# Moving three projection halves between TensorE's first three slots of a group

**Trace summary.** How to read it: one execution, slowest core, us unless ns; L and a number is a source line. 1 busy time by engine, 2 the same in 40 slices (tenths; PEclk the granted TensorE clock), 3 DMA queues, 4 the chain that set the end, 5 groups by cost and what they waited for, 6 DMA issues and landing times.

```text
span 695.7 us, 32935 instructions; the slowest of 8 cores (689.4 to 695.7 us)
## 1 busy us (share of the span) xinstructions
PE 566.9 (81%) x14475; PEld 392.6 (56%) x14475; DVE 532.9 (77%) x1244; ACT 334.4 (48%) x987; POOL 286.1 (41%) x376
## 2 busy tenths in 40 slices
PE   1268357968699788998999899988998999689757
PEld 0145235756475666557756775576656755565323
DVE  0686996689897996899789988997899789842641
ACT  1257333752276538743774376447643763322221
POOL 4004603060956244643564356344634461531420
PEclk9979758988899789999999999999999999759887
DMA  6600000011000200002100110011002000110000
GB/s 180 217 1 2 7 25 2 4 34 64 2 4 5 63 3 4 4 4 63 35 4 3 47 51 4 3 55 44 3 4 64 5 4 3 63 35 3 31 31 31
DMA packets 10324, 21.05 MB, mean 30 GB/s; under 512 B 963, under 2 KB 963, under 8 KB 10182
## 3 DMA queue, kind: packets, MB, share of 16 engines
q1 hardware_dynamic: 10182, 18.95, 8.5%
HBM read 14.75 MB, written 4.19 MB: 27 GB/s over the span
## 4 chain that ended last, share of the span: by engine, by line
DVE 47%; PE 25%; issue 13%; ACT 11%; POOL 3%; DMA 1%; SPq 0%; POOLq 0%; ACTq 0%; DVEq 0%
DVE outer L1112 13%; DVE inv L1116 12%; ACT z_q L824 6%; PE bank L498 6%; DVE acc L1025 6%; PE bank L499 4%; PE bank L500 4%; PE chain_ps L545 3%; PE bank L533 3%; DVE inv L1096 2%; DVE inv_t L1122 2%; PE o_ps L545 2%; DVE v_tok L1089 1%; DVE k_tok L1082 1%; DVE w_part L977 1%
## 5 line engine op out<-in xcount | busy, mean ns | idle before, releaser
L1025 DVE SCALAR_TENSOR_TENSOR acc<-raw,params,acc 128x256 f32<-128x256 f32 x288 | 123.0, 485 | 15.0 <-ACT acc L712 14.5
L1112 DVE TENSOR_TENSOR outer<-inv 128x30 f32<-128x30 f32 (+14 forms) x240 | 88.6, 369 | 6.8
L1116 DVE TENSOR_TENSOR inv<-inv,outer 128x30 f32<-128x30 f32 (+14 forms) x240 | 87.2, 363 | 8.0
L591 PE MATMUL bank<-w_o,o_gated 128*128 128x512 f32 x128 | 65.7, 640 | 4.1 <-issue 4.1
L747 ACT ACTIVATE u_sb<-chain_ps 128x128 f32<-128x128 f32 x64 | 18.1, 283 | 102.3 <-PE chain_ps L545 102.2
L611 PE MATMUL bank<-w_f,late_rows 128*128 128x512 f32 x128 | 64.6, 633 | 0.0
L1441 POOL TENSOR_TENSOR o_rstd<-o_var,minus_half 128x16 f32<-128x16 f32 x16 | 48.4, 3033 | 27.2 <-DVE o_var L1138 27.2
L533 PE MATMUL bank<-kq 32*32 32x64 f32 x2048 | 55.2, 220 | 3.8 <-issue 3.5
L1413 POOL TENSOR_TENSOR kv_tok<-v_tok,k_norm 128x1024 f32<-128x1024 f32 x8 | 15.3, 1911 | 96.1 <-issue 96.1
L545 PE MATMUL chain_ps<-rhs,inv_t 32*32 32x32 f32 x2048 | 31.7, 199 | 26.5 <-DVE inv_t L1127 23.4
L751 ACT ACTIVATE state<-state_ps 128x128 f32<-128x128 f32 x64 | 17.6, 276 | 68.9 <-PE state_ps L545 68.7
(11 more groups left out here) (179 smaller groups left out, 1548.3 us busy)
## 6 DMA issues: line engine op xcount, KB each, us to landing
x_in<-in_x_dram SPq DMA_DIRECT2D x8, 512.0 KB, 4.3
late_rows<-in_x_dram SPq DMA_DIRECT2D x7, 512.0 KB, 5.4
out_dram<-late_rows SPq DMA_DIRECT2D x12, 256.0 KB, 2.1
late_rows<-in_L_attn_Wk_dram SPq DMA_DIRECT2D x4, 256.0 KB, 6.5
late_rows<-in_L_attn_Wq_dram SPq DMA_DIRECT2D x4, 256.0 KB, 8.9
late_rows<-in_L_attn_Wv_dram SPq DMA_DIRECT2D x4, 256.0 KB, 9.4
late_rows<-in_L_attn_Wg_dram SPq DMA_DIRECT2D x4, 256.0 KB, 10.3
z_q<-in_L_ffn_weight_dram SPq DMA_DIRECT2D x2, 512.0 KB, 7.5
```

The lines of the kernel that those rows point to most:

```text
L591: last = pe.matmul(b[:], o_gated[:, kc, P * n:P * n + P], w_o[:, kc], start=(kc == 0), stop=(kc == Q4 - 1))
L1025: dve.scalar_tensor_tensor(a[:, m], r[:, m, j:j + G], conv_w[:, t, 2 * half + m, j:j + 1], a[:, m], ALU.mult, ALU.add).then_inc(conv_made. ...
L1112: dve.tensor_tensor(o, inv[:, j + 1:, j:j + 1].broadcast_to([P, n, j]), inv[:, j:j + 1, 0:j].broadcast_to([P, n, j]), ALU.mult).then_inc(s ...
L1116: dve.tensor_tensor(inv[:, j + 1:, 0:j], inv[:, j + 1:, 0:j], o, ALU.add).then_inc(s.sem, 1)
```

**Starting point.**

- time, median of 3 runs: 698.22 us (697.7 to 700.06)
- the profiled execution: 697.54 us; span of its slowest core 695.7 us
- spans of the 8 cores: 689.4 to 695.7 us
- mean granted TensorE clock: 0.909 to 0.918
- TensorE busy: 566.9 us (81%)
- VectorE busy: 532.9 us (77%)
- ScalarE busy: 334.4 us (48%)
- GpSimd busy: 286.1 us (41%)
- chain that ended last, by engine: VectorE 47%, TensorE 25%, issue 13%, ScalarE 11%

**Computes.**

```
x = x + layernorm(attn(layernorm(x)))        # x: 8 x 2048 x 512, f32
x = x + layernorm(ffn(layernorm(x)))         # ffn: both operands rounded to an fp6 grid in blocks of 32
# attn: 16 heads of 32 channels
q, k, v = silu(causal_conv4(x @ Wq)), ...    # q and k then scaled to length 1 per head
beta    = sigmoid(x @ Wb)
for t in tokens:                             # S: 32 x 32 per head
    err = (v_t - k_t S) * beta_t
    S   = S + outer(k_t, err)
    o_t = q_t S
out = (rmsnorm(o) * silu(x @ Wg)) @ Wo
```

**Modification.** Three entries of the plan that is used for bodies 0 to 7 are written anew. The same 60 matmuls as before stand behind the first `read_state`, `solve` and `update`, in the same order among themselves: 12, 24 and 24 of those in slots 0 to 2 become 36, 12 and 12. Bank numbers, waits and the other engines' orders stay. In body 0, which has no recurrence, a small step on the weights' maxima (`spread_max(2)`) stands ahead of slot 2; q0.1 moves from behind it to ahead of it.

```diff
-        plan = ("k1.0", "k1.1 q0.0", "q0.1 beta",
+        plan = ("k1.0 k1.1 q0.0", "q0.1", "beta",
                 "", "q1.0 q1.1", "v0.0",
                 "gram0+v0.1", "gram1+v1.0", "gram2+v1.1",
```

**Predicted.** TensorE, VectorE and ScalarE were taken to set the first 20 us of a body in turns, VectorE alone the rest. Seven bodies at 2 us each give 14 us: 698.2 - 14 = 684 us, range 674 to 697 us.

**Outcome.** Change in run time: -1.3%.

| | before | changed |
|---|---|---|
| time, median | 699.14 us (697.7 to 701.07, 4 runs) | 690.92 us (3 of 4 runs between 689.96 and 691.35) |
| ratio | | 0.9871, 95% interval 0.9844 to 0.9898 |
| the profiled execution, span of its slowest core | 697.54 us, 695.7 us | 691.35 us, 689.6 us |
| median span of the 8 cores | 692.45 us | 685.15 us |

The other three have a median of 690.5 us. The kernel is 1.3% faster: about 9 us by the ratio, 8.6 us between 699.14 and 690.5.

A forecast was written before the change was run, and what follows sets the result against it.

The forecast's parts named there:

- A wait of about 2.3 us, filled with 2.6 us of work: TensorE's wait for VectorE's inverse, 2.26 us in the body shown, takes 24 matmuls of about 0.11 us each, 2.6 us.
- the first solve 0.35 us later: In the body shown, the 24 matmuls outlast the wait, so its first solve comes 0.35 us later.
- The update 0.95 us earlier: First update in the body shown: 0.95 us earlier, because only 12 matmuls instead of 24 stand ahead of it.
- The idle time also costs clock: Behind TensorE's wait one body runs 4.8 us at 1.2 GHz; a filled wait should leave projections at 2.4 GHz more often.
- VectorE gets back 2.5 us in the body it was worked out for, 1 us where the wait was short, 3 us where the clock was low: Estimate through the queues of VectorE's gain: about 2.5 us in the body shown, 1 us with short idle, 3 us with low clock.
- keeps it: Later in a body VectorE has hardly a wait to lose, so it keeps the time it got back.
- its wait for ScalarE's normalised rows: VectorE waits 3.15 us for ScalarE's normalised rows, while ScalarE itself waits 1.97 us on TensorE.
- Two us a body, seven bodies, 14 us: Sum over the seven bodies of this form: 2 us gained in each, 14 us off 698.2 us.
- this discount: The gain is put at 2 us a body because TensorE is nearly full itself.
- The way to the other side: First solve 1.2 us late in all seven bodies, later gain lost to ScalarE's fixed order: 706 us; slower by over 0.3%: 0.09.

**Why the prediction was right in its direction and range, and too large in its size.**

The forecast was 684 us with 674 to 697 us as the range; measured were 690.9 us, a gain of about 9 us instead of 14.

**The main cause, shown.** The kernel is faster because two things come together at the start of seven bodies. TensorE does 24 matmuls of the projections while it waits for the inverse (the wait fell from 23.4 to 8.4 us over the kernel), so that the next read of the state no longer stands behind them; and only 12 matmuls instead of 24 stand ahead of the first update, so that ScalarE gets the new state, and with it its next copies, earlier. A kernel with the filled first slot alone had a ratio of 0.9962 (0.9938 to 0.9986), one with the lighter second slot alone 1.0004 (0.9978 to 1.0030), both together 0.9871 (0.9844 to 0.9898). The copy that the second solve needs came at 10.92 us of a body before, at 9.31 us with the fill alone, at 10.92 us with the light slot alone and at 8.84 us with both. VectorE, which had set the pace, waited 41.6 us instead of 50.7 in the seven bodies, close to the 9.6 us by which they became shorter.

**A wait of about 2.3 us, filled with 2.6 us of work; the first solve 0.35 us later.** Right in kind. The mean wait fell from 2.78 to 0.59 us, and the copy of the first solve moved from 3.11 to 3.43 us, by 0.32 us in the mean of 56 bodies. That this is so near the 0.35 us is partly luck: those were worked out for one body, and by body (means of the eight cores) the shift was between 0.15 us earlier, where the wait had been 4.4 us, and 1.14 us later, where it had been 1.6 us.

**The update 0.95 us earlier, as a by-product.** The direction was right, the weight was not seen: the state's copy came 1.6 us earlier, at 5.62 instead of 7.22 us, part of it because of the higher clock: with 24 repeated matmuls in the wait and nothing moved, it came 0.56 us earlier. The prediction took the earlier update for a by-product and gave it no price. The runs give the fill alone 2.7 us of the 9, and the lighter slot alone nothing that its interval shows.

**The idle time also costs clock.** Right about the level: 35 of 56 stretches behind the first solve had a mean granted clock under 0.9, then 2. The Trainium skill, "TensorE: Matmul & The Clock Gate", section "What's actually happening", says that the array's clock is gated to 1.2 GHz when the engine is idle and is 2.4 GHz when it is busy. The trace agrees on the two levels: the stretch behind a 5.12 us wait ran at 0.50, and with the wait down to 1.98 us it ran at 1.00. What the clock gives back alone is not known. With 24 matmuls in the wait that nothing needs, the low stretches fell to 4 of 56, and the ratio was 0.9984 (0.9965 to 1.0003), 1.1 us at best estimate; but these matmuls are work too, and TensorE had 50 to 59% of the chain in that kernel. And part of the low clock only moved: 11 of 56 stretches were low behind the second solve, where none had been.

**VectorE gets back 2.5 us in the body it was worked out for, 1 us where the wait was short, 3 us where the clock was low, and keeps it.** In the mean its sums of the squared keys came 1.66 us earlier, the next inverse began 1.37 us earlier, and the body was 1.37 us shorter. By body the estimates were better than their sum: the sums came 1.92 us earlier in that body, 0.81 us earlier in the one with the shortest wait and 3.38 us earlier in the first of the two with the longest waits; but only 0.19 us earlier in the second of these. "Keeps it" failed in the third body, where 1.74 us at the sums were 0.17 us at the inverse. The way to VectorE was also another one in the main: the prediction went by its wait for ScalarE's normalised rows, and that gave back 2.1 us in seven bodies (11.6 to 9.5), while 5.4 us came from the wait for ScalarE's tanh for beta (5.8 to 0.4), which the prediction does not name, and 3.5 us from the wait for the convolutions' first products (12.8 to 9.3); the wait for TensorE's products of keys and queries took 2.5 us back.

**Two us a body, seven bodies, 14 us.** This is the term that was off: it measured 1.37 us, 9.6 us in all. Five of the seven bodies gained 1.90 us each in the mean, and the second and third next to nothing (+0.09 and -0.17 us). Two things are seen to work against the gain.
- TensorE became nearly full. It comes late to the first solve in 22 of 56 bodies (the copy after 3.3 us or more, in none before), and the chain that ended last turned from VectorE 47% to TensorE 52%. With 32 matmuls a group taken out of the gate's projection, the kernel before kept its time (ratio 1.0004) while the changed one went from 690.5 us (three runs) to 686.1 us; between the two cut kernels the change is worth 2.20 us a body, and 1.23 us in the third. The prediction named this discount and took it to be inside its 2 us, which is about the value without it.
- TensorE waits for ScalarE's copy ahead of the second solve instead, 10.9 us in all instead of 1.8. The kernels run don't price this wait by itself; it was longest in the second body, 3.06 us in the mean of the cores, which gained nothing, and where the change is worth no more than 0.48 us between the two cut kernels either.

The Trainium skill, "Perfetto Trace Analysis", section "Optimization Strategy", says that the most contended engine of a kernel can change over time and that interleaving such regimes can help. The trace agrees on the first half: in one body of the kernel before, the chain that ended last runs on VectorE through the inverse at the body's end and on TensorE from the first solve at 184.24 us on. Projections moved into the seam between the two shortened the kernel, ratio 0.9871.

**The way to the other side.** That a late first solve would cost 1.2 us in all bodies did not come about: it was late by 0.32 us in the mean and by 1.14 us in one body of the seven, and the copies behind it came 1.6 and 2.1 us early.

**What to carry to other kernels.**

When an engine with a queue in order waits for another one, move work that stands behind the wait ahead of it, and look in the same step at what its other consumers then wait for: here the fill alone gave 2.7 us, and with half of the matmuls ahead of the next hand-over taken away as well it gave 9. Before the gain is summed, ask how much slack the engine that takes the work has left; a cut of its work elsewhere that leaves the time alone before the change and shortens it after shows that the limit has moved. Keeping TensorE busy with matmuls that nothing needs raised its clock and gave little here, 1.1 us of 699 at best estimate: where it is nearly full, they can use up what the clock gives. And read the gain by body: here five bodies gave what was forecast for all seven, and two gave next to nothing.

**What the runs showed of the hardware.**

TensorE stops in some bodies in the middle of 32 small matmuls that have no wait between them. In the kernel before this was at 472.20 us; in the changed kernel it is at the same place of the program. First the kernel before, then the changed one:

```profile
471.86 0.35 PE L545 MATMUL o_ps<-state,kq 32*32 32x32 f32 x17
473.80 0.32 PE L545 MATMUL o_ps<-state,kq 32*32 32x32 f32 x15 [1.60 <-issue]
```

```profile
464.00 0.35 PE L545 MATMUL o_ps<-state,kq 32*32 32x32 f32 x17
466.23 0.32 PE L545 MATMUL o_ps<-state,kq 32*32 32x32 f32 x15 [1.89 <-issue]
```

The stop was 1.60 us before and 1.89 us after, behind the 17th of the 32 matmuls both times, and 2.90 us at the same place in the kernel with the first slot filled alone, so it follows the instruction and not the clock on the wall. In the changed kernel the granted clock was 0.86 in the first 2 us behind it and 0.50 in the next 2; in the kernel before it stayed at 1.00. What it waits for was not tried.
